# Top-k shifted by 19 positions against the slot, in a kernel of 22 slots of 64 positions

**Profile.** How to read it: one execution, slowest core, us unless ns; L and a number is a source line. 1 busy time by engine, 2 the same in 40 slices (tenths; PEclk the granted TensorE clock), 3 DMA queues, 4 the chain that set the end, 5 groups by cost and what they waited for, 6 DMA issues and landing times.

```text
span 3857.5 us, 42584 instructions
## 1 busy us (share of the span) xinstructions
PE 3131.8 (81%) x10352; PEld 1436.0 (37%) x10352; DVE 3098.3 (80%) x11251; ACT 1908.7 (49%) x4401; POOL 2109.7 (55%) x2084
## 2 busy tenths in 40 slices
PE   3795326678888797989898879998888889899888
PEld 1453212234333343434343434343443333344434
DVE  4444399999999999999898999998989999965322
ACT  2212215556555555656556555556575655566122
POOL 3000027777777777767665677676656766766000
PEclk9997558899899898999998989999888999999566
DMA  0120102222222221212121222121212222211000
GB/s 14 33 66 18 47 14 57 68 54 63 59 59 65 54 63 51 68 44 69 40 62 40 62 55 63 49 63 46 60 40 56 62 57 54 62 50 44 3 0 3
DMA packets 87059, 186.55 MB, mean 48 GB/s; under 512 B 40216, under 2 KB 42173, under 8 KB 86816
## 3 DMA queue, kind: packets, MB, share of 16 engines
q0 software_dynamic: 66560, 135.40, 13.8%
q1 hardware_dynamic: 20256, 48.48, 4.1%
HBM read 182.69 MB, written 1.05 MB: 48 GB/s over the span
## 4 chain that ended last, share of the span: by engine, by line
DVE 48%; PE 30%; issue 5%; ACT 3%; POOL 2%; DMA 1%; SPq 0%; DVEq 0%; ACTq 0%; POOLq 0%
DVE mx_W L1370 10%; PE mx_acc L1048 7%; PE mx_O L1060 5%; DVE mx_G L1520 5%; PE mx_area L1094 4%; DVE mx_mx_part L1544 3%; DVE mx_row L1498 3%; DVE mx_hot L1495 3%; DVE mx_S L1387 2%; DVE mx_I L1386 2%; PE mx_D L1038 2%; POOL mx_G L1017 2%; DVE mx_hot L1497 2%; PE mx_area L1104 1%; PE mx_area L1110 1%
## 5 line engine op out<-in xcount | busy, mean ns | idle before, releaser
L1017 POOL DMA_INDIRECT mx_G<-in_kv_table,mx_slot_i x2048 | 2078.7, 1015 | 1428.5 <-issue 539.9
L1048 PE MATMUL mx_acc<-mx_W,mx_table 128*128 128x512 f32 x2048 | 1138.9, 639 | 0.0
L1295 ACT ACTIVATE mx_G<-mx_G,mx_slot_w 128x128 f32<-128x128 f32 x2048 | 702.6, 394 | 373.2 <-DMA mx_G<-in_kv_table,mx_slot_i 373.2
L1229 ACT ACTIVATE mx_W<-mx_D 128x512 f32<-128x512 f32 x1024 | 606.4, 592 | 437.9 <-PE mx_D L1038 431.9
L1370 DVE SCALAR_TENSOR_TENSOR mx_W<-mx_D,mx_W 128x512 f32<-128x512 f32 x1024 | 705.3, 690 | 146.3 <-ACT mx_W L1229 111.5
L1038 PE MATMUL mx_D<-mx_U,mx_pick_b 96*128 96x512 bf16 x1024 | 415.8, 406 | 228.5 <-DVE mx_W L1370 227.5
L1048 PEld LDWEIGHTS mx_acc<-mx_W,mx_table 128*128 128x128 f32 x2048 | 419.7, 207 | 199.5 <-issue 112.6
L1253 ACT ACTIVATE mx_PT<-mx_area 128x512 f32<-128x512 f32 x480 | 244.3, 509 | 353.6 <-PE mx_area L1098 184.2
L1074 PE MATMUL mx_area<-mx_KTa,mx_QTa 64*128 64x512 f32 (+3 forms) x384 | 209.2, 630 | 166.6 <-DVE mx_mx_part L1544 119.7
L1060 PE MATMUL mx_O<-mx_PT,mx_KVs 128*65 128x512 f32 (+3 forms) x768 | 314.1, 491 | 8.4 <-ACT mx_PT L1253 6.4
L1520 DVE TENSOR_TENSOR mx_G<-mx_G 128x1024 f32<-128x1024 f32 (+2 forms) x384 | 299.6, 780 | 17.5 <-ACT mx_G L1295 5.6
(11 more groups left out here) (341 smaller groups left out, 4636.8 us busy)
## 6 DMA issues: line engine op xcount, KB each, us to landing
mx_table<-in_kv_dense SPq DMA_DIRECT2D x64, 512.0 KB, 3.7
mx_G<-in_kv_table,mx_slot_i POOLq DMA_INDIRECT x2048
cv_table<-in_c_idft SPq DMA_DIRECT2D x12, 512.0 KB, 3.4
cv_table<-in_c_dft SPq DMA_DIRECT2D x6, 512.0 KB, 3.4
cv_table<-in_c_idft SPq DMA_DIRECT2D x4, 256.0 KB, 3.1
out_h<-mx_xc SPq DMA_DIRECT2D x4, 256.0 KB, 3.6
mx_G<-in_c_pick SPq DMA_DIRECT2D x1, 672.0 KB
st_h<-in_tok_W,em_ids POOLq DMA_INDIRECT x32, 2.5
```

The source lines that it names most:

```text
L1017: pool.indirect_dma_start(G[g % RING][:, r, :], None, a["kv_table"], bass.IndirectOffsetOnAxis(slot_i[n % 2][:, k, r:r + 1], 0))\
L1048: pe.matmul(acc[:, :], table[:, tile, :], W[c % TILE_RING][:, :], start=(tile == 0), stop=(tile == TILES - 1)).then_inc(applied, 1)
L1229: act.activation(W[c % TILE_RING][:, :], D_ps[c % 3][:, :], ACT.Exp).then_inc(p_done, 1)
L1295: last = act.activation(rows, rows, ACT.Copy, scale=slot_w[n % 2][:, k, i:i + 1])
```

**Timings so far.**

| | before |
|---|---|
| median of 3 runs | 3861.14 us |
| profiled execution, its own time | 3859.26 us |
| its span in the profile | 3857.5 us |
| granted TensorE clock, mean | 0.883 |
| TensorE busy | 3131.8 us (81%) |
| VectorE busy | 3098.3 us (80%) |
| ScalarE busy | 1908.7 us (49%) |
| GpSimd busy | 2109.7 us (55%) |

**Task.**

```python
def _pk(x, Wq_pk, pk_keys):
    q = (x @ Wq_pk).reshape(b, n, P, HEADS, DIM_KEY).transpose(2, 0, 1, 3, 4)
    sim = jnp.einsum('pbnhd,pkhd->pbnhk', q, pk_keys)
    scores, idx = jax.lax.top_k(sim, PK_TOPK)
    index = (idx[0][..., :, None] + idx[1][..., None, :] * NUM_KEYS).reshape(b, n, HEADS, 256)
    score = (scores[0][..., :, None] + scores[1][..., None, :]).reshape(b, n, HEADS, 256)
    final_scores, pk_idx = jax.lax.top_k(score, FINAL_TOPK)
    return softmax(final_scores), jnp.take_along_axis(index, pk_idx, axis=-1)
kv_scores, ind = _pk(...)            # ind: plus an offset for each head
k = jnp.einsum('bnhk,bnhkd->bnhd', kv_scores, keys_table[ind])
v = jnp.einsum('bnhk,bnhkd->bnhd', kv_scores, values_table[ind])
sim = jnp.where(causal, jnp.einsum('bihd,bjhd->bhij', q, k), neg)
out = jnp.einsum('bhij,bjhd->bhid', softmax(sim), v)
...
```

**Change tried.** The loops over positions begin at 18 instead of 0. The top-k pieces of a pair lie 19 positions later against the slot (VectorE: from position 3 to 22; ScalarE's part of it: from 4 to 23), and the `X_ps` uses that feed or follow it move along: `qpk`, `sim` and `U`. `Y(n, 0, 1)` moves from position 60 to position 0 of the next slot, and `proj 0` from 59 to 60. In each position of VectorE the mask is still the last piece.

```diff
+FIRST = 18
...
     if t < PAIRS:
-        uses += [(0, ("qpk", t, 0)), (31, ("qpk", t, 1))]
-        uses += [(2, ("sim", t, 0)), (3, ("sim", t, 1)), (33, ("sim", t, 2)), (34, ("sim", t, 3))]
-        uses += [(37, ("U", t, 0)), (38, ("U", t, 1))]
+        uses += [(18, ("qpk", t, 0)), (50, ("qpk", t, 1))]
+        uses += [(21, ("sim", t, 0)), (22, ("sim", t, 1)), (52, ("sim", t, 2)), (53, ("sim", t, 3))]
+        uses += [(56, ("U", t, 0)), (59, ("U", t, 1))]
     if 0 <= t - 1 < PAIRS:
-        uses += [(5, ("U", t - 1, 2)), (6, ("U", t - 1, 3)), (40, ("post", t - 1, 0))]
+        uses += [(24, ("U", t - 1, 2)), (26, ("U", t - 1, 3)), (40, ("post", t - 1, 0))]
...
-                 (48, ("Y", n, 0, 0)), (55, ("Y", n, 1, 0)), (60, ("Y", n, 0, 1))]
+                 (48, ("Y", n, 0, 0)), (55, ("Y", n, 1, 0))]
     if 0 <= t - 3 < PAIRS:
-        uses += [(4, ("Y", t - 3, 1, 1))]
+        uses += [(0, ("Y", t - 3, 0, 1)), (4, ("Y", t - 3, 1, 1))]
...
-            uses += [(59, ("proj", b, 0))] + [(60 + k, ("proj", b, k)) for k in range(1, 4)]
+            uses += [(60 + k, ("proj", b, k)) for k in range(4)]
...  TensorE, ScalarE and VectorE:
-            for q in range(SLOTS * SLOT):
+            for q in range(FIRST, SLOTS * SLOT):
...  ScalarE:
-                n, r = divmod(q - 4, SLOT)
+                n, r = divmod(q - FIRST - 5, SLOT)
                 if 0 <= n < PAIRS:
                     T(n, r // 32, r % 32)
...  VectorE:
-                n, r = divmod(q - 3, SLOT)
+                n, r = divmod(q - FIRST - 4, SLOT)
                 if 0 <= n < PAIRS:
                     T(n, r // 32, r % 32)
```

**Predicted.** The prediction took VectorE to set the pace from about 570 to 3385 us, with TensorE nearly full only at the end. Its sum was 3861 - 32 + 5 + 3 - 10 = about 3827 us, in a range of 3788 to 3860.

**Effect.** Change in run time: +0.7%.

The changed kernel takes 3880.46 us, the median of 10 runs (3875.13 to 3908.37), against 3858.00 us before in 10 runs that were timed beside it. The ratio is 1.007, with a 95% interval of 1.0049 to 1.0091: it is slower, by about 22 us by the medians and 27 us by this ratio, which goes by the means.

A forecast was written before the change was run, and what follows sets the result against it.

The forecast's parts named there:

- the 10 us of saving in the full slots: Full slots: costly `hot` beside TensorE's second score pass, ahead of two output projections; 10 us of their 66.8 us idle saved.
- VectorE sets the pace of the full slots: From about 570 to 3385 us: VectorE is the pacing engine, busy 475.37 of 500 us against TensorE's 424.61.
- The dense part starts 32 us earlier, less 3 us for a gather: Opening: dense work may begin about 32 us earlier; one wait at the head for first-block gathers costs about 3 us.
- The returned top-k work costs 5 us in slot 16: Slot 16: last 19 positions of the last top-k fall where VectorE has room but TensorE is nearly full; 5 us back.
- The way to the other side: Full slots: third `hot` meets a combine, 3 us in each of 15, 45 us back, about 3882 us; slower had chance 0.10.

**Why the prediction was wrong.**

The forecast was 3827 us, faster by 34; the measured time is 3880.46 us, slower by 22 (ratio 1.007, interval 1.0049 to 1.0091). The step that failed is the 10 us of saving in the full slots: they lost 56.8 us instead.

**The main cause.** In each of a slot's 64 positions VectorE does one piece of a top-k and then a mask, and each mask frees one of TensorE's three banks. The shift changes which top-k pieces of VectorE stand beside which work of TensorE, in a schedule where TensorE can be at most three positions ahead of VectorE's masks. The changed kernel has heavy pieces at positions 47 to 51 (four `hot` of about 2.8 us each, and a combine, a sum of gathered rows, in the same position as the third) and light ones from 52 to 63. TensorE's second score pass, the matmuls of the attention scores and of their weighted sum from position 40 on, runs through all of them. In the heavy part TensorE comes to the end of its three positions and stops: in slot 4 it stood 2.80 us for a mask. In the light part TensorE is slower than VectorE, and VectorE stands. Here is TensorE at the heavy place, and VectorE's masks of positions 60 to 64 in slot 4 (64 is position 0 of the next slot), each with start, duration, idle before and who ended it:

```profile
1219.66 1.02 PE L1095 MATMUL mx_area<-mx_QTa,mx_KTa 65*128 65x512 f32 x2
1223.48 0.39 PE L1039 MATMUL mx_D<-mx_U,mx_pick_b 96*128 96x512 bf16 x1 [2.80 <-DVE mx_W L1371]
```

```profile
1251.44 0.69 DVE L1371 SCALAR_TENSOR_TENSOR mx_W<-mx_D,mx_W 128x512 f32<-128x512 f32 x1 [1.28 <-ACT mx_W L1230]
1252.05 1.10 DVE L1392 MAX8 mx_V<-mx_S 128x8 f32<-128x64 f32 x8
1253.83 0.69 DVE L1371 SCALAR_TENSOR_TENSOR mx_W<-mx_D,mx_W 128x512 f32<-128x512 f32 x1 [0.68 <-ACT mx_W L1230]
1254.44 1.10 DVE L1392 MAX8 mx_V<-mx_S 128x8 f32<-128x64 f32 x8
1256.63 0.69 DVE L1371 SCALAR_TENSOR_TENSOR mx_W<-mx_D,mx_W 128x512 f32<-128x512 f32 x1 [1.09 <-ACT mx_W L1230]
...
1259.27 0.69 DVE L1371 SCALAR_TENSOR_TENSOR mx_W<-mx_D,mx_W 128x512 f32<-128x512 f32 x1 [0.97 <-ACT mx_W L1230]
...
1261.36 0.69 DVE L1371 SCALAR_TENSOR_TENSOR mx_W<-mx_D,mx_W 128x512 f32<-128x512 f32 x1 [0.42 <-ACT mx_W L1230]
```

What ends these waits is ScalarE's exponential, which stands between TensorE's tile and the mask, and it in turn waited for TensorE in 452.1 of its 459.1 us:

```profile
L1230 ACT ACTIVATE mx_W<-mx_D 128x512 f32<-128x512 f32 x1024 | 606.0, 592 | 459.1 <-PE mx_D L1039 452.1
```

In slots 2 to 6 this is 39.3 us of waits against 13.3 before, 5.2 us a slot, while VectorE's busy time stayed (851.1 and 853.8 us in the five slots). Two parts of it were taken away one at a time. With the combines one position later, off the third `hot`, the waits fell by 2.3 us a slot and the kernel took 3861.53 us. With about 3 us of TensorE's matmul work taken out beside the light pieces, which leaves out part of the attention output, they fell by 2.5 us a slot and the kernel took 3849.52 us, while the kernel before gained only 4 us by the same cut (3848.99 us). The two were not run together; their sum, 4.8 us, is close to the 5.2 in these slots. In slots 7 to 15 the later combines brought only 0.4 us a slot, while waits of positions 0 to 11 grew by 1.5 us; why they did stays open. Where TensorE has still more work beside the light pieces, the loss is largest: slots 6, 10 and 14, with the second layer's projections at 60 to 63, waited 6.4 us there against 0.0 before and make up 28.4 of the 56.8 us.

**VectorE sets the pace of the full slots.** Right on average, and the reason for the mistake. It was busy for 475.37 of 500 us, but TensorE with 424.61 was near enough that single groups of positions belonged to TensorE. The share over 500 us does not show that.

**The dense part starts 32 us earlier, less 3 us for a gather.** Right in kind. The first mask came 26.8 us earlier (540.3 against 567.1), slot 1 started 30.0 us earlier, and after slot 1 25.8 us of it were left, against 29 forecast. The wait for the first gathered block was 8.97 us on ScalarE against 3.37 before, so 5.6 us more and not 3.

**The returned top-k work costs 5 us in slot 16.** Too small in this profile: slot 16, the first without a new top-k, took 10.3 us more, and its first twenty positions 11.0. The forecast reasoned that VectorE has room in that slot. From its first position to the twentieth, and from there to the last mask, before and then after:

```profile
3403.30:3459.30 56.00, 55.49 (x190) 25.23 (x192) 27.34 (x57) 38.06 (x85) 38.81 (x40) 1.00 0.18 46
3459.30:3563.90 104.60, 96.17 (x352) 44.54 (x349) 62.15 (x144) 62.73 (x154) 69.56 (x72) 0.95 0.18 46
```

```profile
3434.30:3501.30 67.00, 63.64 (x208) 28.27 (x206) 58.78 (x190) 42.27 (x98) 41.74 (x43) 1.00 0.18 47
3501.30:3605.20 103.90, 95.90 (x354) 45.13 (x355) 62.68 (x147) 62.33 (x149) 66.47 (x69) 0.93 0.18 45
```

The twenty positions had 27.34 us of VectorE in 56.00 and now have 58.78: more than the stretch was long. 31.4 us came back where VectorE had 28.7 us free, and they came back in positions in which TensorE had been busy for 55.49 of 56.00 us. The twenty positions grew by 11.0 us, the rest of the slot by nothing. With gathers released earlier, and with the score matmuls put back, the twenty positions took 67.0 us as well, but the rest of the slot was shorter, and the whole slot took 4.2 and 7.2 us more than before. So the 11 us at its head repeat, and how much of them the rest gives back varies.

**The full slots save 10 us, because `hot` now lies beside the second score pass and ahead of output projections.** This is the step that failed. The projections' wait did fall, by 6 us (66.8 to 60.5), but the masks' rose by 49 (146.3 to 195.4), and slots 2 to 15 lost 56.8 us. So this term should have been a cost of about 57 us in place of a saving of 10. The forecast looked at where the heavy pieces went and not at the light ones that follow them: after `hot` come twelve positions with little for VectorE, still inside TensorE's heaviest pass.

**The way to the other side: `hot` and combine in one position, 3882 us, with a chance of 0.10.** Its time came out within 2 us of the median, and that is in part luck. It put 45 us on this one mechanism. With the combines moved the kernel was about 20 us faster, and the waits of slots 2 to 6 fell by 2.3 of 5.2 us a slot; the other part of the loss, TensorE beside the light pieces, it did not name. The chance was too low. With the combines moved the loss against before shrinks from 0.70% to 0.17%.

The sum for the profiled executions: -25.8 to the start of slot 2, +56.8 to that of slot 16, +10.3 in it, -2.7 behind the last mask, together +38.6 us. The medians say +22. The kernel with gathers released three masks earlier, profiled at 3883.47 us, reached slot 16 at 3432.5 us against 3434.3 here and needed 12.7 us less from there to the end, so most of the other 17 probably lies in slot 16 and behind it. The granted clock behind the last mask was 0.67 there and 0.66 here, and 0.65 before; how much of the 12.7 us that explains stays open.

The Trainium skill, in Perfetto Trace Analysis, section Optimization Strategy, says that when the most-contended engine changes over time, interleaving the regimes can help. The trace agrees that it changes, and on a finer scale: within slot 4 it is VectorE for positions 48 to 51 (13.17 of 14.00 us) and TensorE for 60 to 63 (10.00 of 10.00). The change put VectorE's light pieces beside TensorE's heavy stretch, and the time rose.

Ruled out as the main cause: TensorE's small matmuls as such (with the score matmuls `qpk` and `sim` of the second top-k step back at their old positions the waits fell by 1.0 us a slot and the kernel took 3883.21 us, no gain clear of noise) and late gathers (with gathers released three masks earlier, ScalarE's waits on them fell from 21.1 to 5.6 us a slot and the time stayed at 3882.76 us).

**What to carry to other kernels.**

In a software pipeline with a short lead (here three positions), add up each engine's work over windows of that length, at every place of the period; the average over the period hides where the other engine is the slower one. When a shift moves heavy pieces to a good place, look at once at where the light ones went: they cost as much when they fall beside the other engine's heaviest stretch. A start-up gain is earned once, a bad window in each of the slots: 4 us in each of 14 outweighed 26 us at the head.

**What the runs showed that was not expected.**

- Moving each combine of about 2.8 us by one position, at the heavy place within an unchanged group of positions, was worth 20 us (ratio 1.0070 to 1.0017), although the group's work as a whole stayed the same (13.17 and 13.07 us at positions 48 to 51). TensorE was busy for 2.35 us more of that stretch.
- Filling a wait is not the same as gaining it: with three top-k pieces of together about 5 us moved into the waiting positions, those waits fell by 3.8 us a slot, other waits rose by 1.9, and the kernel gained 15 us in all.
